# A new order of the drain between attention and experts, identity transposes in it, and another end of the call

**Trace summary.** The page is one execution under the profiler, slowest core; times in us unless marked ns, Lnnn a source line. Parts: engine busy times, 40 slices in busy tenths (PEclk is TensorE's granted clock), DMA queues, the critical chain, the costliest instruction groups (busy, mean ns, idle before and its releaser), DMA issues.

```text
span 819.4 us, 12383 instructions
## 1 busy us (share of the span) xinstructions
PE 741.8 (91%) x4626; PEld 553.1 (68%) x4626; DVE 448.0 (55%) x1052; ACT 305.0 (37%) x508; POOL 150.7 (18%) x172
## 2 busy tenths in 40 slices
PE   5999999999999997951999999999999999999970
PEld 3453445444545453630999999999998998888860
DVE  4143568676766736575457454555556565655410
ACT  2040122212112113220555355555565656566410
POOL 2133031231404010015201111111211211100000
PEclk9999999999999999965899899999999999999995
DMA  9999999999999979011354354646656666665101
GB/s 343 402 418 390 408 399 379 422 384 422 383 394 397 415 320 411 36 52 32 93 199 162 112 167 160 185 158 209 179 208 182 208 203 224 215 192 191 25 6 20
DMA packets 35517, 198.81 MB, mean 243 GB/s; under 512 B 4830, under 2 KB 5309, under 8 KB 14465
## 3 DMA queue, kind: packets, MB, share of 16 engines
q1 hardware_dynamic: 29680, 187.81, 60.4%
q0 software_dynamic: 5056, 9.09, 6.3%
q10 hardware_dynamic: 720, 1.10, 0.4%
HBM read 188.14 MB, written 9.85 MB: 242 GB/s over the span
## 4 chain that ended last, share of the span: by engine, by line
PE 76%; DMA 9%; DVE 6%; issue 3%; SPq 2%; ACT 1%; POOL 1%; DVEq 0%; POOLq 0%
PE ps L765 8%; PE ps L727 8%; PE ps L951 8%; PE ps L953 7%; PE ps L952 7%; PE ps L973 4%; PE ps L975 4%; PE ps L974 4%; PE ps L981 4%; PE ps L980 4%; PE ps L982 4%; DMA arena<-in_w_out 3%; DMA arena<-in_ctx_turned 3%; PE ps L780 3%; DMA arena<-in_ctx 2%
## 5 line engine op out<-in xcount | busy, mean ns | idle before, releaser
L442 POOL TENSOR_TENSOR small<-small 128x1 f32<-128x1 f32 x64 | 13.2, 206 | 604.0 <-issue 122.3
L953 PE MATMUL ps<-xT,low_a 128*128 128x288 f32 (+5 forms) x384 | 111.2, 290 | 0.0
L1442 DVE TENSOR_TENSOR h_ring<-hid,h_ring 128x288 fp32r<-128x288 f32 (+5 forms) x128 | 55.6, 435 | 97.7 <-ACT h_ring L1137 97.7
L1132 ACT ACTIVATE hid<-ps 128x288 f32<-128x288 f32 (+5 forms) x128 | 50.6, 395 | 151.3 <-PE ps L953 148.8
L765 PE MATMUL ps<-arena 128*64 128x512 f32 (+1 forms) x416 | 96.2, 607 | 5.3 <-DMA arena<-in_ctx 4.1
L1333 DVE TENSOR_TENSOR low_a<-w_raw_a,high_b 128x2048 fp32r<-128x2048 f32 x32 | 73.2, 2291 | 36.9 <-ACT high_b L1072 36.9
L1025 ACT COPY arena<-ps 128x512 f32<-128x512 f32 (+2 forms) x93 | 43.9, 528 | 120.4 <-PE ps L702 68.0
L727 PE MATMUL ps<-arena 128*64 128x512 f32 x384 | 85.5, 596 | 0.8 <-DMA arena<-in_ctx_turned 0.6
L951 PE MATMUL ps<-xT,high_b 128*128 128x288 f32 (+5 forms) x256 | 74.9, 292 | 0.0
L953 PEld LDWEIGHTS ps<-xT,low_a 128*128 128x128 f32 x384 | 73.6, 192 | 0.0
L952 PE MATMUL ps<-xT,high_b 128*128 128x288 f32 (+5 forms) x256 | 73.4, 287 | 0.0
(11 more groups left out here) (192 smaller groups left out, 1621.5 us busy)
## 6 DMA issues: line engine op xcount, KB each, us to landing
arena<-in_ctx_turned SPq DMA_DIRECT2D x48, 1024.0 KB, 22.2
arena<-in_ctx SPq DMA_DIRECT2D x48, 1024.0 KB, 22.7
w_raw_a<-in_w SPq DMA_DIRECT2D x48, 1024.0 KB, 5.0
w_raw_b<-in_w SPq DMA_DIRECT2D x16, 1024.0 KB, 4.9
arena<-in_mask SPq DMA_DIRECT2D x8, 800.5 KB, 26.7
arena<-in_w_qkv SPq DMA_DIRECT2D x3, 1024.0 KB, 9.6
arena<-in_ctx SPq DMA_DIRECT2D x16, 130.0 KB
out<-res SPq DMA_DIRECT2D x8, 256.0 KB, 22.3
```

The costliest lines, as they stand in the source:

```text
L953: mm = pe.matmul(o, w_low[2 * f][:, cols], high[:, k, 0:w.width], start=False, stop=(k == KC - 1))
L1132: nc.scalar.activation(hid[:, c % 2, 0:w.width], bank(c % UP_BANKS)[:, 0:w.width], ACT.Gelu).then_inc(gelu_done, 1)
L1442: dve.tensor_tensor(h_ring[:, c % RING, 1, 0:w.width], hid[:, c % 2, 0:w.width], h_ring[:, c % RING, 0, 0:w.width].bitcast(F32), ALU.subtr ...
```

**Old kernel.**

| what | value |
|---|---|
| median of three timed runs | 818.93 us |
| profiled execution, its own time | 821.06 us |
| its span in the profile | 819.4 us |
| PE / DVE / ACT / POOL busy | 741.8 / 448.0 / 305.0 / 150.7 us |
| granted TensorE clock from 360 to 390 us of the span | 0.50 of full |
| PE busy from 350 to 370 / 370 to 380 us | 8.94 of 20 / 0 of 10 us |
| last indirect add, from issue to landing | 4.5 us |

**Task.**

```python
x = x + layernorm_affine(softmax(mask(LN(x) @ ctx.T / sqrt(512))) @ ctx)   # x (16, 64, 512), ctx (16, 1601, 512)
x = x + attention(LN(x), W_qkv, W_out)                                     # 64 x 64 per batch, one head
xf = LN(x)                                                                 # 1024 tokens
top_v, top_i = top_k(xf @ router_w.T, 2); w = softmax(top_v)
for e in range(8):                                                         # 512 -> 2048 -> 512, gelu
    out += gelu(xf @ w1[e].T) @ w2[e].T * w_e[:, None]
return x + out
```

**Change tried.** The orders of the drain on PE, ACT and DVE change together with the order of the banks. SP loads the last tile's context blocks into the space of the turned context, ahead of the first expert's weights; the arena is laid out for that, and DVE splits two weight blocks within the drain. PE transposes the identity matrix into a bank that is not in use at three places (`keep_busy`). The gathered rows of the first window are turned into three banks in place of one. `fetch` reads the records of a window in one DMA. `add` counts the two buffers of the output apart, and waits only for the add that used the same buffer. The number of further windows is read earlier, and the loop over them stands under a condition.

```diff
-    for kind, t in (("logit", LAST - 2), ("xn", LAST - 1), ("rank", LAST - 2), ("g", LAST - 1), ("u", LAST - 1),
-                    ("s", LAST - 1), ("xn", LAST), ("g", LAST), ("pt", LAST - 1), ("s", LAST), ("out", LAST - 1),
-                    ("u", LAST), ("pt", LAST), ("xr", LAST - 1), ("out", LAST), ("logit", LAST - 1), ("xr", LAST),
-                    ("logit", LAST), ("rank", LAST - 1), ("rank", LAST)):
+    for kind, t in (("logit", LAST - 2), ("xn", LAST - 1), ("rank", LAST - 2), ("g", LAST - 1), ("s", LAST - 1),
+                    ("u", LAST - 1), ("pt", LAST - 1), ("xn", LAST), ("out", LAST - 1), ("g", LAST), ("s", LAST),
+                    ("u", LAST), ("xr", LAST - 1), ("pt", LAST), ("logit", LAST - 1), ("out", LAST),
+                    ("rank", LAST - 1), ("xr", LAST), ("logit", LAST), ("rank", LAST)):
...
+def turn_bank(w, t):
+    return TURN if w.kind or t == 0 else UP_BANKS + t - 1
...
             def load_ctx(p, blk):
-                if p >= 1:
+                if p == LAST:
+                    sp.wait_ge(scored, scored_at(LAST, blk))
+                elif p >= 1:
                     sp.wait_ge(pv_block, summed_at(p - 1, blk))
...
                 for blk in range(NBLK - 1):
-                    if r == LAST:
-                        sp.wait_ge(scored, scored_at(LAST, blk))
-                        load_block(sp, 0, 2 * blk)
-                        load_block(sp, 0, 2 * blk + 1)
...
+                if r == LAST:
+                    for blk in range(NBLK - 1):
+                        sp.wait_ge(pv_block, summed_at(LAST - 1, blk))
+                        load_block(sp, 0, 2 * blk)
+                        load_block(sp, 0, 2 * blk + 1)
...
             def fetch(w, row):
-                for t, (a, m) in enumerate(w.tiles):
-                    pool.dma_start(ahead[w.ring][t][0:m, :], slots_m[bass.ds(row + a, m), :]).then_inc(m_here, 16)
+                n = len(w.tiles)
+                pool.dma_start(ahead[w.ring][:, 0:n, :], slots_m[bass.ds(row, n * P), :].rearrange("(t p) d -> p t d", p=P)
+                               ).then_inc(m_here, 16)
...
             def add(w):
+                for half in range(2):
+                    wait_past(pool, added[half], adds_before(w, half) * 16)
                 for t, (a, m) in enumerate(w.tiles):
                     pool.wait_ge(y_ready, w.at(PER_TILE, t + 1))
...
-                    pool.wait_ge(added, w.at(PER_TILE, t + 1) * 16)
...
+            pool.wait_ge(more_ready, 1)
+            more = in_use(pool)
             add(STATIC[-2])
             add(STATIC[-1])
-            pool.wait_ge(more_ready, 1)
-            more = in_use(pool)
-            with pool.Fori(0, MORE) as i:
...
+            with pool.If(more > 0):
+                with pool.Fori(0, MORE) as i:
...
+            def keep_busy(n):
+                for _ in range(n):
+                    pe.transpose(bank(0)[:, 0:P], ident, ident)
...
             sums(LAST, PV_ORDER[3])
             keys(LAST - 1)
+            own_scores(LAST - 1)
             values(LAST - 1)
-            own_scores(LAST - 1)
+            turn_own_probs(LAST - 1)
             turn_first(LAST)
+            weigh(LAST - 1)
             keys(LAST)
-            turn_own_probs(LAST - 1)
             own_scores(LAST)
-            weigh(LAST - 1)
             values(LAST)
+            turn_second(LAST - 1)
             turn_own_probs(LAST)
-            turn_second(LAST - 1)
+            router(LAST - 1)
             weigh(LAST)
-            router(LAST - 1)
+            ranks(LAST - 1)
+            keep_busy(24)
             turn_second(LAST)
             router(LAST)
-            ranks(LAST - 1)
+            keep_busy(16)
             ranks(LAST)
...
+            keep_busy(72)
...
+                if w.kind == 1:
+                    pe.wait_ge(more_ready, 1)
+                    more = in_use(pe)
...
             route_first(LAST - 2)
+            for j in range(2):
+                split_low(STATIC[0], j)
             route_second(LAST - 2)
             attended(LAST)
+            tops(LAST - 1)
             first_norm(LAST)
-            tops(LAST - 1)
+            copy_pt(LAST - 1)
...
-            copy_pt(LAST - 1)
+            second_norm(LAST - 1)
             tops(LAST)
-            second_norm(LAST - 1)
             copy_pt(LAST)
+            route_first(LAST - 1)
             second_norm(LAST)
-            route_first(LAST - 1)
+            route_second(LAST - 1)
             route_first(LAST)
-            route_second(LAST - 1)
             route_second(LAST)
```

More of the change, by code:

```diff
@@ L167 @@
 PER_BLOCK = [WB] * len(KINDS)
+PER_WINDOW = [1] * len(KINDS)
 PER_TILE = [len(tiles_in(width)) for width in KINDS]
@@ L181, in __init__ @@
         self.turned = self.width > 2 * P
-        self.par, self.ring = kind % 2, kind % 3
+        self.par, self.ring = kind % 2, kind % 4
     def at(self, per_window, k=0):
@@ L202, in yb_of, with adds_before @@
     return (w.at(PER_TILE, t)) % 2 if w.turn is None else 0
+def adds_before(w, half):
+    if w.turn is None:
+        return (w.at(PER_TILE) + 1 - half) // 2
+    return STATIC_ADDS[half] + (w.turn if half == 0 else 0)
+STATIC_ADDS = [(sum(PER_TILE[:EXPERTS]) + 1 - half) // 2 for half in range(2)]
+def turn_bank(w, t):
+    return TURN if w.kind or t == 0 else UP_BANKS + t - 1
 def y_bank(w, t):
@@ L236, in build @@
             pass
-        with (nc.sbuf_tensor("before_b", [P, 13312], F32), nc.sbuf_tensor("w_raw_b", [P, 2, WBLK], F32) as w_raw_b,
-              nc.sbuf_tensor("before_a", [P, 8192], F32), nc.sbuf_tensor("w_raw_a", [P, 6, WBLK], F32) as w_raw_a):
+        with (nc.sbuf_tensor("before_raw", [P, 13312], F32), nc.sbuf_tensor("w_raw_a", [P, 6, WBLK], F32) as w_raw_a,
+              nc.sbuf_tensor("w_raw_b", [P, 2, WBLK], F32) as w_raw_b):
             pass
@@ L246, in build @@
         yb_space = sb("yb_space", [P, 2 * D])
+        low_a = sb("low_a", [P, 6, WBLK], F32R)
         low_b = sb("low_b", [P, 2, WBLK], F32R)
         high_b = sb("high_b", [P, 4, WBLK], F32R)
-        low_a = sb("low_a", [P, 6, WBLK], F32R)
         rows_space = sb("rows_space", [P, 3, D])
@@ L296, in build @@
         ctxT = [view(25600 + i * 4096, 2, KC, BLK) for i in range(NBLK - 1)]
+        ctxb_last = [view(25600 + i * 4096, 2, 4, D) for i in range(NBLK - 1)]
         raw_q, raw_k = [view(17408 + i * WBLK, KC, D) for i in range(2)]
@@ L345, in build @@
         meta_i = [m.bitcast(I32) for m in meta]
-        ahead = [[rt(ROW) for _ in range(3)] for _ in range(3)]
+        ahead = [rt(3, ROW) for _ in range(4)]
         room_row, capacity = rt(EXPERTS), rt(EXPERTS)
@@ L368, in build @@
         ctx_here = [sem(f"ctx_here{b}") for b in range(NBLK - 1)]
+        ctx_last_here = [sem(f"ctx_last_here{b}") for b in range(NBLK - 1)]
         ctxT_here = [sem(f"ctxT_here{b}") for b in range(NBLK - 1)]
@@ L411, in build @@
         y_turned, y_ready = sem("y_turned"), sem("y_ready")
-        added = sem("added")
+        added = [sem(f"added{half}") for half in range(2)]
         block = stack.enter_context(nc.Block())
@@ L454, in load_ctx @@
             def load_ctx(p, blk):
-                if p >= 1:
+                if p == LAST:
+                    sp.wait_ge(scored, scored_at(LAST, blk))
+                elif p >= 1:
                     sp.wait_ge(pv_block, summed_at(p - 1, blk))
                 for b in range(2):
-                    sp.dma_start(ctxb[blk][:, b, :, :],
+                    sp.dma_start((ctxb_last if p == LAST else ctxb)[blk][:, b, :, :],
                                  ctx_in[2 * p + b, blk * BLK:(blk + 1) * BLK, :].rearrange("(p c) d -> p c d", p=P)
-                                 ).then_inc(ctx_here[blk], 16)
+                                 ).then_inc((ctx_last_here if p == LAST else ctx_here)[blk], 16)
             def load_rest(p):
@@ L522, in _ @@
                 for blk in range(NBLK - 1):
-                    if r == LAST:
-                        sp.wait_ge(scored, scored_at(LAST, blk))
-                        load_block(sp, 0, 2 * blk)
-                        load_block(sp, 0, 2 * blk + 1)
-                    if blk == NBLK - 2 and runs(r - 2):
+                    if r < LAST and blk == NBLK - 2 and runs(r - 2):
                         store_sum(r - 2)
@@ L532, in _ @@
                         load_rest(r + 2)
+                if r == LAST:
[3 more added lines that the diff above has]
+                        load_block(sp, 0, 2 * blk + 1)
+                    store_sum(r - 2)
                 if runs(r - 2):
                     store_token(r - 2)
+            sp.wait_ge(pv_block, summed_at(LAST, 0))
             for j in range(6, WB):
-                sp.wait_ge(pv_block, summed_at(LAST, 0))
                 load_block(sp, 0, j)
@@ L557, in _ @@
             more = in_use(sp)
[L558 to L565, removed]
+            with sp.If(more > 0):
+                with sp.Fori(0, MORE) as i:
+                    with sp.If(more > i):
```

(127 more changed lines are left out.)

**Predicted.** The prediction saw the drain between attention and experts thin to one tile's dependency chain, with TensorE mostly waiting. Drain 13 us plus end 10 us made 23 us, 818.9 to about 796 us, 8 times in 10 within 787 to 805.

**Effect.** The edit saved 2.3% of the run time.

The changed kernel took 801.27 us (median of 4 runs, 798.65 to 803.93) against 818.95 us for the kernel before, a ratio of 0.977 (95% interval 0.9747 to 0.9793): 17.7 us faster. The runs of the changed kernel spread over 5 us, those of the kernel before over 1.1 us. The profiled execution of the changed kernel (803.93 us, span 802.2 us) is the slowest of the four, and that of the kernel before (821.06 us) lies 2.1 us above its median, so a gain that is read from two traces is good to some 2 us.

The account below looks back on a forecast made before the run.

Parts of the forecast that it names:

- 13 us for the drain: Between attention and experts: 2.5 + 7 + 1 + 3 + 2 us, less losses and overlaps of 2.5.
- 10 us for the end: After the last add: its 3.40 us wait goes and the skipped empty loop gives 7 us, about 10 us.
- 3.4 us for the wait between the two last adds: End: the last add no longer waits 3.40 us for the one before, which writes from the other buffer.
- 7 us for the empty loop: End: of 17 us after the last add's issue, 7 us taken for the empty 15-turn loop, now skipped.
- The last context blocks: 2.5 us: Drain: the last context blocks no longer queue behind expert weights, so a 2.5 us wait goes.
- The routing order: 7 us: Drain: sixth tile's router and ranks before the seventh's; one send off the end, earlier norm-router-ranks chain, 7 us.
- One fetch for three: 1 us: Drain: one fetch of routing records replaces three, about 1 us gained.
- Three banks and the clock: 3 and 2 us: Drain: three banks remove two waits of 3.0 us in all; full clock gives back about 2 us.
- The term for the clock: Drain: identity transposes cover most of a 16.8 us wait; transposes, router, first products at full clock, about 2 us.
- The lost 1 us for reading the count in the flow of the second expert: Second expert: a register load in its flow, about 1 us lost.
- The other side: Low clock: 72 transposes last 20 us, turn held some 8 us, loop costs nothing, near 823 us; slower 0.03.

**Why the prediction was right in its outcome, and where its steps missed.**

**The cause, outright.** The change made the kernel 17.7 us faster. The new end alone gave 8.4 us (810.47 us in place of 818.82 us), the rest of the change the other 9.3 us by difference. More than half of that comes from sending the routing records of the sixth tile (LAST - 1, the last but one) before those of the last tile are ready: with only the sixth tile's ranks put back behind the last tile's router, the kernel took 806.99 us, 5.7 us more (5.1 us when both are set against their own runs of the kernel before). Forecast were 796 us and a range of 787 to 805 us, from 13 us for the drain and 10 us for the end; 801.27 us lies 5.3 us above the centre, 3.7 us of it in the drain and 1.6 us in the end.

**The end: 3.4 us for the wait between the two last adds and 7 us for the empty loop.** The first term held: the second add starts 1.95 us after the first in place of 5.34 us. The second was right in size, but not by the step named ("the empty loop, now skipped"). With the loop run unguarded the kernel took 800.8 us, as fast as with the condition. With the same unguarded loop placed behind the landing of the last adds it took 807.3 us. So what counts is that the 6 us of the loop do not stand behind the landing. The moved wait alone does that; the condition alone, with the wait ahead of it, was not run. Counted from the landing of the last add (its start and the median time to land), the end of the span came 13.9 us later in the kernel before (800.99 + 4.5 to 819.4), 5.8 us in the changed kernel (791.63 + 4.8 to 802.2), 5.9 us with the unguarded loop ahead of the wait (788.22 + 5.0 to 799.1), and 12.4 us with it behind (787.52 + 4.7 to 804.6).

**The last context blocks: 2.5 us.** The term is about right, though the profiled run of the changed kernel hides it: there VectorE began the last attention read-out (it takes the last tile's cross attention out of PSUM) at 331.45 us, no earlier than the 330.99 us of before. In four other runs whose order is the same up to that point it began at 329.03 to 329.67 us. What differs is the clock. TensorE waits 1.2 us for VectorE ahead of the last tile's sums in every run, and the first 20 products then take 7.90 us in the profiled run of the changed kernel (granted clock 0.50, 1.2 GHz, from 316 to 320 us), 6.21 us in the kernel before and 4.51 us where the clock stayed at 1.00 (2.4 GHz):

```profile
313.81 6.21 PE L765 MATMUL ps<-arena 65*64 65x512 f32 x20 [1.22 <-DVE arena L1250]
314.00 6.21 PE L797 MATMUL ps<-arena 65*64 65x512 f32 x20 [1.22 <-DVE arena L1297]
...
329.67 0.69 DVE L1247 BATCH_NORM_STATS2 small<-ps 128x6 f32<-128x512 f32 x1
```

(The first line is the kernel before, the others the run with the unguarded loop.) Where the 20 products took 6.21 us, from their start to the read-out it was 17.2 us before (313.81 to 330.99) and 15.7 us with the unguarded loop (314.00 to 329.67). Where they took 4.51 us, it was 18.2 us in the kernel with the new end alone, whose drain is the old one (313.98 to 332.21) and 15.2 us with the loop behind the landing (313.87 to 329.03). So the blocks brought 1.5 to 3.1 us, with VectorE's two early splits (they compute the low parts of two weight blocks ahead of the read-out) already paid: with those put behind the routing the read-out followed the last product after 0.15 us in place of 1.17 us.

**The routing order: 7 us.** Undoing it cost 5.1 to 5.7 us, so the size is near, but of the two mechanisms named (one send off the end, an earlier chain of norm, router and ranks) only the first carries it. The last tile's own chain hardly starts earlier: its router columns reached VectorE at 364.55 us (361.08 and 361.71 us in the two runs with the unguarded loop) against 361.36 us before, since its second norm now stands behind the sixth tile's picks and 24 identity transposes stand in front of its turn. The gain is on GpSimd. Before, the last tile's positions (the places of its records in the table) were ready at 367.62 us and its first send started at 370.46 us, 2.8 us later, because the sixth tile's records were still landing; and its two sends then took 2.67 and 1.87 us, beside VectorE's weight splits. Now the send starts 0.4 us after the positions (369.88 to 370.30 us) and the two take 0.99 and 0.96 us. That is 2.4 us and 2.6 us, 5.0 us in all by the traces. Each slowed issue ends 0.8 to 0.9 us after the end of a split (an estimate from the splits' mean of 2.29 us): 373.13 after 372.29 and 375.31 after 374.48 in the kernel before, 374.32 after 373.50 with the sixth tile's ranks late, 376.44 after 375.55 with the splits behind the routing. The Trainium skill, GPSIMD Engine Reference, Key points, says that GpSimd shares its SBUF interfaces with VectorE, with contention when a VectorE instruction has two SBUF inputs. The traces agree: the splits are such instructions, and in the run with all four of them behind the routing the first gather took 2.89 us in place of 1.03 us.

**One fetch for three: 1 us.** From the end of the last send's issue to the first gather it was 4.75 us (375.31 to 380.06) and is 4.37 us (372.55 to 376.92): 0.4 us.

**Three banks and the clock: 3 and 2 us.** From the first turn of gathered rows to the first expert product it was 6.56 us and is 4.99 us (4.19 us in the run with the unguarded loop). With the copies out of the way the turns wait for the gathers, which GpSimd issues 1.4 us apart. Without any identity transposes it was 4.19 us too, at a granted clock of 0.50, so these 1.6 to 2.4 us belong to the banks. The term for the clock failed: the clock did not last. In the run with the unguarded loop it was at 1.00 from 359 to 379 us, though TensorE stood without rows for 3.6 us up to 377.51, and about 0.50 from 379 to 385 us, when the first products began (381.70). Without the transposes the kernel took 802.28 us, 1.0 us more at the median, a difference that the spread of the runs hides, so no gain of the transposes shows.

**The lost 1 us for reading the count in the flow of the second expert.** No such loss shows: from the first expert product to the last it was 404.0 us (390.07 to 794.1) and is 402.7 us (385.27 to 788.0).

**The other side.** Named was slower, near 823 us, by 72 transposes at half clock (20 us) holding the turn back. They took 9.72 us and ended 1.9 us before the rows came, so this did not happen; the 24 ahead of the last tile's turn did hold it back, by 1.8 us.

**What to carry to other kernels.**

At the end of a kernel put whatever needs no result, an empty loop included, between the issue of the last transfers and the wait for their landing; here a loop of 15 empty turns cost 6 us behind that wait and nothing ahead of it. In a drain, get one tile's transfers out and landed before the next tile's are ready, even when VectorE reaches the last tile no sooner for it; here that order was worth 5.1 to 5.7 us. And keep long two-input VectorE instructions away from the moments when GpSimd issues indirect transfers: beside them an issue of 1.0 us took up to 2.9 us. And read a term of a few us from more than one trace: here the clock of one run hid a gain that four other runs show.

**What the runs showed of the hardware that was not expected.**

The clock rose under identity transposes: in the run with the sixth tile's ranks put back behind the last tile's router, TensorE did little else from 367.6 to 377 us, and the granted clock went from 0.50 to 1.00 within it (windows, columns: us, PE busy, granted clock, DMA share, GB/s):

```profile
368.00:370.00 2.00, 2.00 (x11) 0.50 0.07 8
370.00:372.00 2.00, 2.00 (x12) 0.56 0.00 0
372.00:374.00 2.00, 2.00 (x21) 1.00 0.03 4
```

The Trainium skill, TensorE: Matmul & The Clock Gate, Part 4 (PE-mode transpose), has it that a transpose does not count as a busy TensorE in the same way and that full clock does not engage for it. The measurement differs for the 32-bit transposes of this kernel, which the profile lists as MATMUL, and it decides; whether they run in the mode that the page means, no run here shows.

Of GpSimd's transfers only the indirect ones were slowed beside a split: in the changed kernel the issue of the plain fetch of the records fell into the splits (372.23 to 376.71) and took 0.84 us at 373.98, the next one, with none beside it, 0.82 us at 380.58.

The empty loop, run without its condition, fits into less time than it costs. Behind the landing of the last adds it added 6.2 us; ahead of it, it had only the 5.0 us from the start of the last add to its landing, of which 1.48 us are the add's own issue, and added 0.3 us at most (9.4 against 9.1 us). Whether GpSimd's sequencer already goes through the loop while the add is being issued, or the turns are slower after a wait, was not tried and stays open.
